# A recurrent kernel on eight cores: the products with both halves of h share one set of weight loads and are added on VectorE, and the decay of the spiking layer goes to one of two engines slot by slot

## What was changed

The 12 matmuls of a step of h become 8: four with the low half of Wh and the high half of h, 40 columns wide, and four with the high half of Wh that pass the high and the low halves of h side by side, 2 x 28 columns (seven steps), into two sets of sums. They wait for the low half. VectorE adds the two sets by a `tensor_reduce` at the head of its list for the slot, and ScalarE's two tanh read that sum `z`. The decay of a step is done by VectorE in one multiplication, right after the low half, in the slots where its planned load plus 200 is no more than ScalarE's plus 400 (`kept_by_dve`), and by ScalarE as before in the others.

```diff
@@ -110,7 +110,7 @@
 LAST_RATE = 3
 
 H_TURNS = SPIKE_STEPS // 2
-WARM_STEPS = 10
+WARM_STEPS, PAIR_STEPS = 10, 7
 WARM_TOK = (WARM_STEPS - 1) * B
 
 
@@ -271,8 +271,35 @@
 FOLD_AT = [g for g in free_slots(FOLDS_FROM, CHAIN_SLOTS, 300, 1, T - FOLDS_FROM) if all(g not in slots for slots in SUMMED_AT)][:FOLDED]
 
 
+KEEP_DVE, KEEP_ACT = 90 + 110, 400
+
+
 def taps_at(q, g):
     return [i for i, at in enumerate(TAP_SLOTS[q]) if at == g]
+
+
+def dve_load(g):
+
+    shared = [n for n in units_at(W1_AT, g - 2) + units_at(HIDDEN_AT, g - 2) if n % UNITS < SHARED_UNITS]
+    load = sum(69 + 2 * CHUNK_TOKENS[n // UNITS] * 25 // 24 for n in shared)
+    load += sum(160 + 2 * CHUNK_TOKENS[n // UNITS] * 25 // 24 for n in units_at(LOW_AT, g)) + 335 * (g in X3_AT)
+    load += sum(130 + sum(CHUNK_TOKENS[a:b]) * 25 // 24 for q, (a, b) in enumerate(GROUPS) for _ in taps_at(q, g))
+    load += sum(165 * len(gate_steps_at(c, g - at - 1)) for c, at in enumerate(CHUNK_AT))
+    return load + 420 * sum(by_pool(j + 1) == by_pool(j) for j in pieces_at(g)) + 90 * ((g + 1) % SPIKE_STEPS >= SPIKE_STEPS - 2)
+
+
+def act_load(g):
+
+    halves = [n for n in units_at(W1_AT, g - 1) + units_at(HIGH_AT, g)]
+    load = sum(64 + 2 * CHUNK_TOKENS[n // UNITS] * 25 // 24 for n in halves) + 330 * len(pieces_at(g))
+    load += sum(190 + sum(CHUNK_TOKENS[a:b]) * 25 // 24 for q, (a, b) in enumerate(GROUPS) for _ in units_at(SUMMED_AT[q], g))
+    return load + 300 * (g in FOLD_AT)
+
+
+def kept_by_dve(s):
+
+    g = s + LAG
+    return dve_load(g) + KEEP_DVE <= act_load(g) + KEEP_ACT
 
 
 def additions(q):
@@ -334,7 +361,9 @@
         stream = sb("stream", [P, KD, PAD + TOKENS])
 
         stream_split = [sb(f"stream_split{j}", [P, KD, TOKENS], F16) for j in range(2)]
-        h_split = [sb(f"h_split{j}", [P, KD, TOKENS], F16) for j in range(2)]
+        h_pair = sb("h_pair", [P, 2, KD, TOKENS], F16)
+        h_split = [h_pair[:, j] for j in range(2)]
+        z = [sb(f"z{j}", [P, KD, B]) for j in range(2)]
         spikes = sb("spikes", [P, KD, TOKENS], F16)
         u_start, u_mem = sb("u_start", [P, KD, B]), sb("u_mem", [P, KD, B])
         minus_kept = [sb(f"minus_kept{j}", [P, KD, B]) for j in range(2)]
@@ -378,10 +407,12 @@
         view = lambda b, n: b[:, 0:KD * n].rearrange("p (k n) -> p k n", n=n)
 
         ps_rnn_wide, ps_spike_wide = [view(b, WARM_TOK + RNN_TOK // 2) for b in rnn_bank], view(spike_bank, WARM_TOK + SPIKE_TOK)
+        rnn_pair = [b[:, 0:2 * KD * (WARM_TOK + RNN_TOK // 2)].rearrange("p (j k n) -> p j k n", j=2, k=KD) for b in rnn_bank]
+        ps_rnn_halves = [w[:, :, :, WARM_TOK:].rearrange("p j k n -> p k n j") for w in rnn_pair]
         ps_rnn, ps_spike = [w[:, :, WARM_TOK:] for w in ps_rnn_wide], ps_spike_wide[:, :, WARM_TOK:]
         ps_y = view(y_bank, P)
         ps_hid = [view(b, P) for b in hid_bank]
-        rnn_cols, spike_cols = KD * (WARM_TOK + RNN_TOK // 2), KD * (WARM_TOK + SPIKE_TOK)
+        rnn_cols, spike_cols = 2 * KD * (WARM_TOK + RNN_TOK // 2), KD * (WARM_TOK + SPIKE_TOK)
         h_exact = [b[:, rnn_cols:rnn_cols + H_TURNS * KD * B].rearrange("p (k s b) -> p k s b", k=KD, b=B) for b in rnn_bank]
         ps_logits, ps_cond = spike_bank[:, spike_cols:spike_cols + N_ROUTED], y_bank[:, 0:N_ROUTED]
         ps_post = [view(b, 2 * P) for b in hid_bank]
@@ -403,10 +434,12 @@
         state_logs, state_prep, cond_mm = sem("state_logs"), sem("state_prep"), sem("cond_mm")
         cond_copied, w_spike_prep = sem("cond_copied"), sem("w_spike_prep")
         x_hi_done, x_lo_done = sem("x_hi_done"), sem("x_lo_done")
+        z_done = sem("z_done")
         rnn_sums, h_hi_done, h_ready, h_lo_done = sem("rnn_sums"), sem("h_hi_done"), sem("h_ready"), sem("h_lo_done")
         x1_start = sem("x1_start")
         x1_done, x1_hi_done, x1_lo_done = sem("x1_done"), sem("x1_hi_done"), sem("x1_lo_done")
-        spike_sums, membrane, spiked, kept = sem("spike_sums"), sem("membrane"), sem("spiked"), sem("kept")
+        spike_sums, membrane, spiked = sem("spike_sums"), sem("membrane"), sem("spiked")
+        kept, kept_dve = sem("kept"), sem("kept_dve")
         x2_done, x2_hi_done, x2_lo_done = sem("x2_done"), sem("x2_hi_done"), sem("x2_lo_done")
         router_sums, gate_ops, scored = sem("router_sums"), sem("gate_ops"), sem("scored")
         gates_stored, gates_loaded = sem("gates_stored"), [sem(f"gates_loaded{j}") for j in range(2)]
@@ -482,6 +515,7 @@
 
         STORED = [(0, 3), (3, 5), (5, 7), (7, CHUNKS)]
 
+        decays_by_dve = lambda s: sum(kept_by_dve(r) for r in range(s))
         added_h = lambda t: 2 * (t // SPIKE_STEPS) + max(0, t % SPIKE_STEPS - (SPIKE_STEPS - 3))
 
         def wait_lo(engine, n):
@@ -553,12 +587,14 @@
                 wait(pe, h_hi_done, t)
                 wait(pe, x1_done, added_h(t - 1))
                 for mt in range(KD):
-                    products(out[mt], [(wh_split[a][:, k, mt * P:(mt + 1) * P], h_split[0][:, k, last_steps])
-                                       for k in range(KD) for a in range(2)], first=False)
+                    products(out[mt], [(wh_split[1][:, k, mt * P:(mt + 1) * P], h_split[0][:, k, last_steps])
+                                       for k in range(KD)], first=False)
+                m = min(t + 1, PAIR_STEPS)
+                pairs = slice(B * (t + 1 - m), B * (t + 1))
                 wait(pe, h_lo_done, t)
                 for mt in range(KD):
-                    last = products(out[mt], [(wh_split[0][:, k, mt * P:(mt + 1) * P], h_split[1][:, k, last_steps])
-                                              for k in range(KD)], first=False)
+                    last = products(rnn_pair[t % 2][:, :, mt, end - B * m:end], [(wh_split[0][:, k, mt * P:(mt + 1) * P], h_pair[:, :, k, pairs])
+                                                                                 for k in range(KD)], first=False)
                 last.then_inc(rnn_sums, 1)
 
             def spike_inputs(j):
@@ -779,10 +815,9 @@
                 s = g - LAG
                 if g < T - 1:
 
-                    at = ps_rnn[g % 2][:, :, step(g % RNN_STEPS // 2)]
-                    act.wait_ge(rnn_sums, g + 1)
-                    nc.scalar.activation(h_split[0][:, :, step(g + 1)], at, ACT.Tanh, scale=1.0 / W_SCALE).then_inc(h_hi_done, 1)
-                    nc.scalar.activation(h_exact_of(g + 1), at, ACT.Tanh, scale=1.0 / W_SCALE).then_inc(h_ready, 1)
+                    act.wait_ge(z_done, g + 1)
+                    nc.scalar.activation(h_split[0][:, :, step(g + 1)], z[g % 2][:], ACT.Tanh, scale=1.0 / W_SCALE).then_inc(h_hi_done, 1)
+                    nc.scalar.activation(h_exact_of(g + 1), z[g % 2][:], ACT.Tanh, scale=1.0 / W_SCALE).then_inc(h_ready, 1)
                 for j in pieces_at(g):
                     b = j * PIECE // STAGE
                     at = j * PIECE % STAGE
@@ -841,7 +876,7 @@
                 if g - 1 in PROJECT_AT:
                     z_copies(PROJECT_AT.index(g - 1))
                     c_copy(PROJECT_AT.index(g - 1))
-                if 0 <= s < T - 1:
+                if 0 <= s < T - 1 and not kept_by_dve(s):
                     keep(s)
             nc.scalar.preload_act_table_set("natural_log_exp_and_others")
             soften(HEAD, 0)
@@ -1010,11 +1045,19 @@
 
             for g in range(SLOTS):
                 s = g - LAG
+                if g < T - 1:
+
+                    at = step(g % RNN_STEPS // 2)
+                    dve.wait_ge(rnn_sums, g + 1)
+                    nc.vector.tensor_reduce(z[g % 2][:], ps_rnn_halves[g % 2][:, :, at, :], AX_X, ALU.add).then_inc(z_done, 1)
                 if 0 <= s < T:
 
                     i = s % SPIKE_STEPS
                     dve.wait_ge(spike_sums, s + 1)
-                    dve.wait_ge(kept, 1 + KD * s)
+                    if s > 0 and kept_by_dve(s - 1):
+                        dve.wait_ge(kept_dve, decays_by_dve(s))
+                    else:
+                        dve.wait_ge(kept, 1 + KD * (s - decays_by_dve(s)))
                     sums = ps_spike[:, :, B * i:B * (i + 1)]
                     nc.vector.tensor_tensor(u_mem[:], sums, minus_kept[s % 2][:], ALU.subtract).then_inc(membrane, 1)
                     if g in CHUNK_AT:
@@ -1028,6 +1071,9 @@
                     nc.vector.tensor_tensor(h_split[1][:, :, step(g + 1)], h_exact_of(g + 1), h_split[0][:, :, step(g + 1)], ALU.subtract).then_inc(h_lo_done, 1)
                     if (g + 1) % SPIKE_STEPS >= SPIKE_STEPS - 2:
                         add_h((g + 1) // SPIKE_STEPS, (g + 1) % 2)
+                if 0 <= s < T - 1 and kept_by_dve(s):
+                    dve.wait_ge(membrane, s + 1)
+                    nc.vector.tensor_tensor(minus_kept[(s + 1) % 2][:], u_mem[:], minus_a[:], ALU.mult).then_inc(kept_dve, 1)
                 if g == V_AT + 1:
                     dve.wait_ge(v_hi_done, 1)
                     nc.vector.tensor_tensor(v_split[1][:], v_in, v_split[0][:], ALU.subtract).then_inc(v_lo_done, 1)
```

## The computation

```python
# layer 0: x = x + h_seq, 256 steps, one after the other
h = tanh(x_t @ Wx.T + h @ Wh.T)
# layer 1: x = x + spikes, 256 steps
u = a * (u - s) + (1 - a) * (W @ x_t + s @ Vz);  s = u > 1
# layer 2: x = x + (2 shared experts + 8 routed experts, top 2) / 4
# layer 3: x = x + (32-tap convolution, projections, scan over time, output)
```

## The kernel as it stood

| | |
|---|---|
| time, median of 3 | 384.08 us (383.96 to 385.24) |
| profiled execution, its own time | 383.83 us |
| its span, slowest core | 381.8 us (the cores: 378.7 to 381.8) |
| granted TensorE clock of that core | 0.996 |
| TensorE busy | 348.9 us, 91% |
| VectorE busy | 276.0 us, 72% |
| ScalarE busy | 306.8 us, 80% |
| GpSimd busy | 216.5 us, 57% |
| share of the chain that ended last | PE 68%, DVE 14%, ACT 8% |

### Profiler output for the unedited kernel

How to read it: one execution, slowest core, us unless ns; L and a number is a source line. 1 busy time by engine, 2 the same in 40 slices (tenths; PEclk the granted TensorE clock), 3 DMA queues, 4 the chain that set the end, 5 groups by cost and what they waited for, 6 DMA issues and landing times.

```text
span 381.8 us, 22562 instructions; the slowest of 8 cores (378.7 to 381.8 us)
## 1 busy us (share of the span) xinstructions
PE 348.9 (91%) x8918; PEld 333.3 (87%) x8918; DVE 276.0 (72%) x1522; ACT 306.8 (80%) x1503; POOL 216.5 (57%) x409
## 2 busy tenths in 40 slices
PE   0688988999999999999999999999999998979896
PEld 0576877999999999999999899899899987979785
DVE  2566587548555799874467689988677878898884
ACT  4488889978998798889887898888888888976814
POOL 1675656722552157437743497578545764896750
PEclk9999999999999999999999999999999999998999
DMA  4997501000100100001001000010001000100003
GB/s 120 262 328 231 161 5 31 5 5 7 57 5 4 55 8 5 4 16 49 3 5 59 2 7 4 6 58 4 3 3 61 6 3 5 57 31 3 3 2 110
DMA packets 6824, 17.14 MB, mean 45 GB/s; under 512 B 1728, under 2 KB 3008, under 8 KB 6720
## 3 DMA queue, kind: packets, MB, share of 16 engines
q1 hardware_dynamic: 6544, 15.44, 12.8%
q10 hardware_dynamic: 144, 0.27, 0.2%
q0 software_dynamic: 32, 0.00, 0.0%
HBM read 14.62 MB, written 1.08 MB: 41 GB/s over the span
## 4 chain that ended last, share of the span: by engine, by line
PE 68%; DVE 14%; ACT 8%; issue 4%; DMA 4%; SPq 0%; POOL 0%; DVEq 0%; ACTq 0%; POOLq 0%
PE rnn_bank L532 21%; PE hid_bank L532 20%; PE spike_bank L532 14%; PE y_bank L532 14%; DVE dve_bank L985 4%; ACT minus_kept L776 3%; DMA rows<-big_w 3%; DVE hid_lo L1079 2%; ACT w_split L790 1%; DMA small<-small_w 1%; DVE u_mem L1019 1%; DVE w_split L1050 1%; ACT hid_hi L822 1%; ACT h_split L784 1%; DVE h_split L1028 1%
## 5 line engine op out<-in xcount | busy, mean ns | idle before, releaser
L532 PE MATMUL rnn_bank<-h_split,wh_split 128*128 128x40 f16 (+3 forms) x3060 | 131.0, 182 | 12.3 <-ACT h_split L784 5.8
L776 ACT ACTIVATE minus_kept<-u_mem,minus_a 128x4 f32<-128x4 f32 x510 | 123.1, 293 | 18.5 <-DVE u_mem L1019 17.2
L532 PEld LDWEIGHTS rnn_bank<-h_split,wh_split 128*128 128x128 f16 x3060 | 109.8, 98 | 21.8 <-ACT h_split L784 8.9
L532 PE MATMUL hid_bank<-stream_split,w_split 128*128 128x128 f16 (+1 forms) x1728 | 119.7, 214 | 2.5 <-DVE act_g L1059 2.5
L1019 DVE TENSOR_TENSOR u_mem<-spike_bank,minus_kept 128x8 f32<-128x8 f32 x256 | 41.8, 163 | 79.9 <-PE spike_bank L532 56.6
L532 PEld LDWEIGHTS hid_bank<-stream_split,w_split 128*128 128x128 f16 x1728 | 92.8, 98 | 2.6 <-DVE act_g L1059 2.6
L532 PE MATMUL spike_bank<-spikes,v_split 128*128 128x40 f16 (+3 forms) x2040 | 91.9, 180 | 1.8 <-DVE spikes L1022 1.1
L532 PE MATMUL y_bank<-hid_hi,w_split 128*128 128x128 f16 (+1 forms) x864 | 90.5, 214 | 1.3 <-DVE hid_lo L1079 0.8
L1196 POOL TENSOR_TENSOR hid<-hid,gates_all 128x256 f32<-128x256 f32 (+1 forms) x72 | 59.0, 821 | 38.6 <-ACT hid L814 27.8
L1207 POOL TENSOR_TENSOR tap_sum<-tap_sum,tap_product 128x128 f32<-128x128 f32 (+2 forms) x114 | 64.5, 575 | 26.4 <-ACT tap_product L837 26.2
L532 PE MATMUL y_bank<-hid_lo,w_split 128*128 128x128 f16 (+1 forms) x432 | 74.5, 214 | 0.0
(11 more groups left out here) (144 smaller groups left out, 424.3 us busy)
## 6 DMA issues: line engine op xcount, KB each, us to landing
rows<-big_w SPq DMA_DIRECT2D x14, 512.0 KB, 9.9
gates_all<-gates_scratch SPq DMA_DIRECT2D x7, 512.0 KB, 3.8
stream<-x_t SPq DMA_DIRECT2D x1, 896.0 KB, 15.2
small<-small_w SPq DMA_DIRECT2D x1, 772.0 KB, 5.8
small<-small_w SPq DMA_DIRECT2D x1, 571.0 KB, 12.8
gates_all<-gates_scratch SPq DMA_DIRECT2D x2, 256.0 KB, 3.1
out_t<-stream SPq DMA_DIRECT2D x2, 256.0 KB, 2.6
small<-small_w SPq DMA_DIRECT2D x1, 384.0 KB, 5.1
```

What stands on the lines that cost most here:

```text
L532: last = nc.tensor.matmul(out, w, v, start=first and j == 0, stop=j == len(pairs) - 1, skip_group_check=True)
L776: nc.scalar.activation(minus_kept[(s + 1) % 2][:, k, :], u_mem[:, k, :], ACT.Copy, scale=minus_a[:, k, 0:1]).then_inc(kept, 1)
```

## Timing with the edit

Run time went up by 10.5%.

The changed kernel takes 425.34 us (424.54 to 426.23, 4 runs) where the kernel before took 384.66 us beside it: 1.1054 times as long, 95% interval 1.1024 to 1.1083. It lies 23 us above the top of the predicted range.

A forecast was written before the change was run, and what follows sets the result against it. TensorE was taken to set the pace from about 100 us, with VectorE binding heavy slots after the change. Light slots -8 us, heavy +11 and first slots about +3 gave +6 us: 390 us, between 372 and 402 8 times in 10.

The forecast's parts named there:

- slots with much VectorE work: Heavy slots of the loop of h: about 1.37 us, bound by VectorE; some 150 at +0.07 us on average, +11 us.
- the first slots: Start of the chain, where TensorE already waits for h and the addition only lengthens the loop: about +3 us.
- The matmuls: Per step of h, eight matmuls instead of twelve cost 0.20 us where 0.29 stood: about 0.09 us less on TensorE.
- 23 us if nothing else binds: TensorE's saving of about 0.09 us a slot over 255 slots; the prediction expected something else to bind.
- put 0.28 us on it: Growth of VectorE's cycle per slot from the hold of about 0.15 us, the addition (0.08) and half the decays (0.05).
- The light slots: Slots with little VectorE work: about 1.1 us, still bound by TensorE; some 90 at -0.09 us, -8 us.
- The decays: Half of the decays, done by VectorE, add 0.05 us to its cycle per slot.

## Looking back

### Why the prediction was wrong

The forecast was 390 us (372 to 402), the measured time 425.34 us against 384.66. The direction was right, by terms that the prediction named (slots with much VectorE work, the first slots), and the size was about a seventh of what came: +6 us for +40.7.

**Main cause: the addition of the two sets of sums sits on VectorE's in-order list inside the loop of h.** Put alone into the kernel before, with all twelve matmuls and every decay where it was, it took 427.68 us, 42 us more (one run). The whole change without it, with the tanh reading the first set of sums and the product of Wh's high half and h's low half left out of h, took 376.45 us. The decay's move alone took 384.19 us for 385.39. So the addition accounts for the loss, and nothing else in the change does.

**The matmuls: right as a price, wrong as a saving.** Eight matmuls were forecast at 0.20 us in place of 0.29. The chain shows them at 0.22, and at 0.20 in other slots. "23 us if nothing else binds" was too much even without the addition: 9 us came. In a stretch of little VectorE work 34 steps gained 0.08 us each (36.85 us for 39.61). The first 45 steps gained nothing, and neither did 32 steps with much VectorE work (39.52 us for 39.60, VectorE busy for 38.15); from 100 to 300 us TensorE's weight loads waited 7.4 us in place of 2.5 for the low half, which comes from VectorE.

**The step that failed: a slot was taken as the larger of two engines' sums.** The prediction added up VectorE's work (0.73 us in a slot of the lightly loaded stretch, 1.09 in one of the heavily loaded), put 0.28 us on it, compared this with TensorE's 1.1, let the larger win, and took +0.07 us for the mean of 150 slots. But the two don't simply run beside each other any more. The sums must reach the tanh through VectorE, and whatever VectorE is doing when they are ready is finished first. By the trace, over steps 45 to 250 the loop is a ring with these mean times, in ns: last matmul to start of the addition 261, addition 167, hand-off 47, ScalarE's pair 277, hand-off 46, subtraction 165, to the matmuls with the low half 107, those to the end of the sums 275. Their sum, 1,345, is the slot that was measured, 1.35 us (1.21 before). Of TensorE's work only these last four matmuls stand in it, and what TensorE is still busy with ahead of them (107 ns, 56 where it is free). The wait ahead of the addition, 261 ns where a free VectorE takes 37, wasn't in the forecast at all. Where both engines were free the ring was shorter than the mean slot before: seven steps in a row, from 84 to 91 us, took 1.05 to 1.06 us each. It is the waits that made it longer.

The averages hid a part as well. Taken slot by slot from the trace before, the same rule of the larger gives 15 to 21 us of loss past step 45 (an estimate; it depends on how TensorE's own pace is taken), where the forecast had 3 for its 240 slots and 30.8 came. The loss lies where VectorE had most to do: past step 45 the 84 steps with over 1 us of VectorE work lost 26.9 us, the 77 with under 0.8 us lost 0.7. In the heavily loaded stretch 32 steps went from 39.60 to 47.39 us, 1.48 us each; the prediction's own 1.37 for such a slot was nearer to this than the +0.07 that went into its sum.

That this wait is the other work on the list was shown by cutting it: with most convolution taps and experts' low halves done on 4 columns only, and the rest of that work left out, the changed kernel took 397.93 us and the kernel before 376.61. The gap fell from 40.7 to 21.3 us, past step 45 from 30.8 to 10.3, and the mean wait ahead of the addition from 0.26 to 0.12. Whether single long operations or the amount of work on the list make the wait stays open, as these two runs have less of both; in the heavily loaded stretch of the changed kernel VectorE was busy for 41.60 of 47.39 us. The Trainium skill says in "Perfetto Trace Analysis", section "Optimizing Scalar/DVE Operations", that VectorE or ScalarE can cause bubbles on other engines without being saturated, and that breaking up instructions may then help. The trace agrees with the first half: VectorE was busy for 78% of the span while TensorE's matmuls idled 35.2 us behind the tanh. The second half wasn't tried; the run shortened the instructions and didn't split them.

**The light slots: wrong.** Some 90 slots were to run at TensorE's new pace of 1.1 us and gain 8 us. The 34 steps of the lightly loaded stretch went from 39.61 to 41.01 us, 1.21 us each; without the addition they took 36.85. A light slot can still hold operations that are in the way: in one of this stretch the addition starts 0.57 us after its sums, behind an expert's `act_g` (0.33 us on the chain) and `hid_lo` (0.40).

**The first slots: right in kind, too few of them.** +3 us was forecast for a longer loop, and the sum (90 and 150 other slots) leaves about 15 slots to it. The first 15 steps lost 3.7 us, but the 30 behind them 6.4 more. Between 60 and 72 us, and often from 30 us on, the chain goes round two lists: tanh, ScalarE's high half of a weight piece (0.34 us), VectorE's low half of it (0.33 to 0.40), and only then the next addition. This was read from the chain and not tried by a run.

**The decays: the price hardly mattered.** Their 0.05 us per slot was counted against VectorE. Alone they cost nothing, and with the addition in place the kernel with them was no slower than without (1.1054 and 1.1074 times, intervals overlapping).

### What to carry to other kernels

Before moving an operation into a recurrence, write down the ring with every hand-off, and add to each visit of an in-order engine the wait for what stands ahead of it on its list, not the engine's mean load. An engine at 72% that is visited once per step, late and with slack, can't be assumed free when it is visited twice, with the first visit on the way to the next step. Where a step must pass through such an engine, its long operations have to be short or elsewhere first; here cutting them took two thirds of the loss away past step 45, and leaving the addition out took all of it.

### What the runs showed of the hardware

The first tanh got longer by reading its input from SBUF: the 128x8 operation that read PSUM took 177 ns (median), the one that reads `z` in SBUF 209 ns, and 178 ns where the change was run without the addition and with the input in PSUM. It sits on the loop in every step. The Trainium skill states in "VectorE: DVE Perf Modes", section "The TRN2 errata — SBUF-src ops pay a fixed extra latency per instruction", 224 cycles plus the elements for ScalarE out of SBUF and 172 out of PSUM at 1.2 GHz. That makes 43 ns more, an estimate from that page; the trace has 32 ns for the duration, and the second tanh starts 115 ns after the first in place of 73, 42 ns more. The second tanh, which writes PSUM, got no longer itself (162 ns for 173), so the pair takes 277 ns for 245.

TensorE's granted clock fell to 0.75 on the mean between 60 and 100 us, where the kernel before had 1.00:

```profile
60.00:100.00 40.00, 35.58 (x831) 31.01 (x832) 30.09 (x199) 24.50 (x128) 18.74 (x39) 0.75 0.06 10
```

In the 40 us ahead of it TensorE had been busy for 29.53 us, 34.80 before. In that mean stretches at the lower level, 1.2 GHz, are mixed with those at 2.4; from 60 to 72 us the level was the lower one:

```profile
60.00:72.00 12.00, 10.24 (x197) 8.91 (x198) 9.51 (x61) 7.57 (x38) 5.28 (x9) 0.50 0.12 16
```

In those 12 us none of the 40 longest pieces of the chain is TensorE's: they are `w_split`, the tanh, `z` and gate operations. So there the lower clock held up nothing that the chain shows. In 13 steps between 61 and 84 us the four matmuls with the low half took about 0.37 us for 0.28, some 1.2 us together (an estimate): by this its fall is a small part of the 40.7 us. That TensorE's waits brought it down fits the order of events and wasn't tried.
